# Mixing weights and two more steps of attention weights turned by DMA instead of TensorE

**Profiler page.** The page is one execution under the profiler, slowest core; times in us unless marked ns, Lnnn a source line. Parts: engine busy times, 40 slices in busy tenths (PEclk is TensorE's granted clock), DMA queues, the critical chain, the costliest instruction groups (busy, mean ns, idle before and its releaser), DMA issues.

```text
span 289.2 us, 7510 instructions; the slowest of 8 cores (284.3 to 289.2 us)
## 1 busy us (share of the span) xinstructions
PE 271.5 (94%) x2675; PEld 175.7 (61%) x2675; DVE 254.5 (88%) x696; ACT 184.6 (64%) x439; POOL 161.4 (56%) x206
## 2 busy tenths in 40 slices
PE   5969998999999999999999999999999999999980
PEld 1624685766677665576766676767756656666650
DVE  2777999979888999999999899999996899869896
ACT  1333998998999989498846679897233640326400
POOL 4399996028757598907713605595885042343572
PEclk9989999999999999999999999999999999999997
DMA  6892009302320187030640701609410000000002
GB/s 146 244 326 84 2 2 307 133 1 85 121 75 0 49 142 213 1 72 5 66 82 2 145 6 24 125 2 170 178 57 2 0 3 0 0 3 0 2 27 82
DMA packets 34821, 21.60 MB, mean 75 GB/s; under 512 B 26208, under 2 KB 32608, under 8 KB 34656
## 3 DMA queue, kind: packets, MB, share of 16 engines
q1 hardware_dynamic: 33632, 19.67, 26.7%
q10 hardware_dynamic: 1152, 1.45, 1.8%
HBM read 13.24 MB, written 1.57 MB: 51 GB/s over the span
## 4 chain that ended last, share of the span: by engine, by line
PE 80%; DVE 9%; issue 4%; DMA 3%; ACT 2%; POOL 1%; ACTq 0%; DVEq 0%
PE ps L550 33%; PE ps L556 16%; PE ps L651 11%; PE ps L624 7%; PE ps L666 6%; PE ps L611 5%; DMA beta_t<-in_beta 3%; DVE sp L833 2%; PE ps L599 1%; DVE ln_st L864 1%; PE ps L617 1%; DVE xn L885 1%; DVE xn L1037 1%; DVE xn L882 1%; DVE x_res L1042 1%
## 5 line engine op out<-in xcount | busy, mean ns | idle before, releaser
L550 PE MATMUL ps<-w,ht 128*128 128x384 f16 x432 | 74.6, 326 | 0.3 <-DVE ht L933 0.3
L695 ACT ACTIVATE sp<-sp,neg_max 128x512 f32<-128x512 f32 x96 | 68.8, 719 | 7.8 <-DVE neg_max L833 7.5
L833 DVE CUSTOM_DVE_ANT_0 sp<-ps,maskb 128x512 f32<-128x512 f32 x96 | 63.5, 684 | 0.7 <-PE ps L666 0.5
L550 PEld LDWEIGHTS ps<-w,ht 128*128 128x128 f16 x432 | 42.0, 98 | 26.8 <-issue 2.1
L1115 POOL TENSOR_TENSOR w<-hf,w 128x384 f16<-128x384 f32 x32 | 30.6, 967 | 46.6 <-ACT w L786 46.5
L556 PE MATMUL ps<-ident,sp 128*128 128x128 f32 x288 | 37.6, 276 | 0.4 <-DVE o_n L964 0.4
L711 ACT ACTIVATE pt<-ps 128x512 f32<-128x512 f32 x59 | 32.4, 596 | 7.0 <-PE ps L556 6.8
L556 PEld LDWEIGHTS ps<-ident,sp 128*128 128x128 f32 x288 | 32.0, 141 | 6.6 <-issue 3.3
L550 PE MATMUL ps<-h_t,w 128*128 128x512 f16 (+1 forms) x135 | 26.4, 349 | 2.8 <-issue 2.8
L651 PE MATMUL ps<-w,wt 128*128 128x384 f16 x144 | 26.6, 326 | 0.0
L786 ACT ACTIVATE w<-hf 128x384 f16<-128x384 f32 x32 | 16.1, 520 | 12.7 <-DVE hf L1013 12.4
(11 more groups left out here) (103 smaller groups left out, 531.1 us busy)
## 6 DMA issues: line engine op xcount, KB each, us to landing
u_sb<-in_weights SPq DMA_DIRECT2D x4, 576.0 KB, 6.8
adj_mix<-in_adj SPq DMA_DIRECT2D x2, 1024.0 KB, 5.8
row_t<-in_rows SPq DMA_DIRECT2D x1, 1920.0 KB, 10.7
adj_mix<-in_weights SPq DMA_DIRECT2D x3, 576.0 KB, 5.7
out<-x_res SPq DMA_DIRECT2D x8, 192.0 KB, 1.9
maskb<-in_adj SPq DMA_DIRECT2D x4, 256.0 KB, 8.6
maskb<-in_adj ACTq DMA_DIRECT2D x4, 256.0 KB, 2.6
pt<-in_weights SPq DMA_DIRECT2D x2, 384.0 KB, 10.7
```

The costliest lines, as they stand in the source:

```text
L550: last = nc.tensor.matmul(dst, left(c, a), right(c, b), start=(n == 0), stop=(n == len(terms) - 1))
L695: nc.scalar.activation(sp[:, r, :], sp[:, r, :], ACT.Exp, bias=neg_max[:, n:n + 1], scale=-1.0, accum_out=z_att[:, n:n + 1]).then_inc(expe ...
L833: nc.vector.tensor_tensor_reduce(sp[:, r, :], ps[:, SCORE_BANKS[n % G], :], maskb[:, t, :], -SCORE_SCALE, BIG, ALU.add, ALU.min, neg_max[: ...
```

**Timings so far.**

| | us |
|---|---|
| median of 3 runs (lowest, highest) | 288.65 (288.37, 290.95) |
| profiled execution: its time | 290.91 |
| profiled execution: span of the slowest core, of the fastest | 289.2, 284.3 |
| TensorE busy on the slowest core | 271.5 (94%) |
| VectorE | 254.5 (88%) |
| ScalarE | 184.6 (64%) |
| GpSimd | 161.4 (56%) |
| TensorE share of the chain that ended last | 80% |
| granted clock, median of die 0, of die 1 | 0.992, 0.993 |

**Task.**

```python
h = relu(layernorm(x));  x = x + attention(h, adj)      # 12 heads of 32, 512 nodes, D = 384
h = relu(layernorm(x));  x = x + mixing(h, adj)         # 2 layers

# attention, each head
scores = q @ k.T / sqrt(32) + beta * adj
probs  = softmax(where(adj > 0, scores, -9e15))
out    = probs @ v

# mixing, each layer
a     = softmax(h @ h.T / sqrt(384))
delta = a * adj
attn  = delta / (sum(delta, -1) + 1e-10)
ctx   = (attn * upper) @ hl + diag(attn) * hs + (attn * lower) @ hr   # hl, hs, hr = h @ W.T + b
h     = relu(layernorm(ctx) * g + beta)
```

**Change tried.** All 16 tiles of mixing weights are crossed. Their pass of division goes: the code for a crossed "wt", which was there but not used, lets ScalarE write the high part to `nat` with the inverse sum as its scale, VectorE the remainder with the same scalar, and a DMA transpose brings both into `wt`. The crossed steps of graph 1's attention become the 8 whose number is no multiple of 3 (32 units instead of 24), and GpSimd computes all of their remainders, where VectorE had every other one. The units that VectorE copied out of PSUM in graph 1 are now all in crossed steps. Slots, lags and the holding times by which PSUM banks are placed are all new; the diff is cut to examples of them.

```diff
--- before.py
+++ after.py
@@ -71,7 +71,8 @@
        "pr": LAYERS * MATS * T, "wt": LAYERS * T, "cx": LAYERS * T}
 
 CROSSED = {"h1": set(), "xt": set(), "wt": set(), "steps": set()}
-CROSSED["steps"] = {(1, k) for k in range(0, STEPS, 2)}
+CROSSED["steps"] = {(1, k) for k in range(STEPS) if k % 3}
+CROSSED["wt"] = {(b, k) for b in range(B) for k in range(LAYERS * T)}
...
-put("ad", 0, 35.38)
+put("ad", 0, -7.93)
...
-put("cx", 1, 137.91, 146.8, 149.11, 152.4, 222.43, 254.38, 292.68, 327.23)
+put("cx", 1, 147.6, 149.06, 150.45, 155.16, 225.91, 244.84, 260.47, 281.31)
...
-put("ad", 1, 441.03)
+put("ad", 1, 101.34)
...
-put("wt", 1, 132.23, 133.66, 136.89, 141.54, 185.65, 193.86, 218.11, 239.81)
+put("wt", 1, 126.52, 131.44, 138.88, 141.66, 169.99, 176.51, 193.67, 202.58)
...
-HELD = {"cx": 0.85, "h1": 1.16, "ot": 0.21, "pr": 1.03, "pv": 0.79, "qk": 2.07, "tu": 0.84, "u": 1.23, "v": 0.8, "wt": 1.05, "xt": 1.11}
+HELD = {"cx": 2.53, "h1": 1.53, "ot": 1.41, "pr": 2.29, "pv": 1.53, "qk": 2.96, "tu": 1.32, "u": 2.86, "v": 0.86, "wt": 5.49, "xt": 1.76}
...
@@ -250,7 +251,7 @@
 
 POOL_BLOCKS = {(0, 0), (0, 1), (0, 4), (0, 5), (0, 6), (0, 7), (1, 2), (1, 4), (1, 6), (1, 7)}
 
-POOL_LOWS = {(b, n) for b in range(B) for n in range(UNITS) if n % 2 == 0}
+POOL_LOWS = {(b, n) for b in range(B) for n in range(UNITS)}
 ```

More of the change, by code:

```diff
@@ L142 @@
[L142 to L163, removed]
@@ L164 @@
-put("wd", 1, 137.46, 137.46, 146.69, 147.02, 192.82, 211.28, 232.97, 270.55)
-put("wt", 1, 132.23, 133.66, 136.89, 141.54, 185.65, 193.86, 218.11, 239.81)
-put("xt", 1, 99.57, 109.08, 115.44, 118.93, 151.18, 155.99, 156.51, 157.36)
-LAGS = {
[11 rows of a table removed]
+put("ad", 0, -7.93)
+put("co", 0, -149.4)
+put("cx", 0, 66.77, 68.23, 70.28, 72.08, 91.71, 99.25, 99.66, 99.66)
+put("ex", 0, 58.91, 58.98, 61.55, 62.39, 81.68, 81.68, 81.68, 85.83)
+put("fo", 0, 95.85, 100.4, 111.76, 116.08)
+put("h1", 0, -188.37, -139.07, -93.77, -93.77)
@@ new lines @@
+put("la", 0, -373.32, -314.42, -307.85, -306.46, 44.83, 51.92, 51.92, 51.92, 67.83, 69.46, 72.44, 73.06, 92.91,
+    100.11, 100.68, 104.59)
+put("lb", 0, -213.51, -205.49, -189.36, -156.61, 48.75, 53.47, 53.47, 53.79, 69.78, 70.9, 73.77, 73.77, 96.38,
+    105.53, 108.16, 114.04)
+put("mk", 0, -126.24, -86.29, -78.09, -57.62)
+put("ot", 0, 11.18, 14.43, 19.72, 25.44, 29.62, 35.55, 39.34, 41.96, 41.96, 46.44, 49.57, 50.34)
+put("pr", 0, 56.22, 56.22, 59.6, 59.65, 59.65, 61.23, 61.23, 61.9, 62.09, 62.19, 63.21, 63.21, 73.25, 76.87,
+    81.37, 81.37, 82.28, 82.36, 84, 84.82, 84.82, 87.02, 87.59, 87.59)
@@ new lines @@
+put("pv", 0, 8.49, 13.33, 15.09, 17.75, 26.84, 29.72, 29.72, 40.47, 40.47, 45.46, 45.7, 49.79)
+put("qk", 0, -71.52, -55.43, -26.17, -0.35, 1.84, 11.79)
+put("rw", 0, 61.85)
+put("tu", 0, 3.47, 3.65, 4.83, 5.4, 5.62, 9.12, 9.12, 9.84, 9.84, 12.32, 12.32, 12.33, 16.29, 16.29, 16.29,
+    16.29, 18.55, 19.27, 19.27, 21.91, 21.91, 23.37, 25.77, 25.77, 28.2, 28.2, 28.2, 29.26, 29.26, 30.72,
+    30.72, 33.29, 33.87, 36.42, 36.42, 37.19, 39.06, 39.06, 41.44, 42.41, 42.41, 42.41, 44.35, 44.35, 44.9,
+    47.6, 47.6, 47.6)
@@ new lines @@
+put("u", 0, 56.86, 56.89, 57.18, 57.18, 77.57, 78.61, 80.13, 80.68)
+put("v", 0, -50.29, -46.91, -37.04, 5.29)
+put("vs", 0, -18.85, 22.44, 119.37, 119.37)
+put("wd", 0, 60.95, 63.23, 63.23, 63.23, 82.1, 82.1, 82.77, 92.2)
+put("wl", 0, -230.83, -196.69, -185.47, -169.36, -158.51, -145.45, first=3)
+put("wm", 0, -179.08, -109.73)
+put("wm", 0, -7.43, 22.58, 28.2, 30.93, 31.94, 61.12, first=3)
+put("wr", 0, -72.6, -47.99)
+put("wt", 0, 61, 63.71, 64.26, 65.21, 83.76, 83.76, 84.89, 89.49)
+put("wv", 0, -199.94)
@@ new lines @@
+put("x1", 0, -305.13)
+put("xt", 0, 53.32, 53.7, 54.62, 54.85, 70.45, 72.97, 74.65, 74.65)
+put("ad", 1, 101.34)
+put("cx", 1, 147.6, 149.06, 150.45, 155.16, 225.91, 244.84, 260.47, 281.31)
+put("en", 1, 112.9, 173.29, 190.57, 342.96, 389.15, 389.15, 394.53, 416.11)
+put("ex", 1, 126.96, 130.44, 131.72, 142.21, 167.91, 167.91, 184.77, 196.49)
+put("fo", 1, 299.31, 347.15, 384.73, 421.85)
+put("h1", 1, 14.03, 16.77, 16.77, 16.77)
+put("la", 1, -43.65, -43.51, -43.51, -43.51, 92.13, 94.99, 118.63, 118.63, 144.28, 146.2, 147.9, 151.99,
+    230.06, 242.61, 260.46, 309.57)
@@ new lines @@
+put("lb", 1, 7.43, 7.43, 7.86, 9.25, 102.5, 108.86, 120.2, 120.2, 145.86, 149.1, 149.88, 155.61, 235.2, 271.96,
+    338.21, 342.32)
+put("mk", 1, 33.2, 41.55, 43.32, 47.61)
+put("mm", 1, 37.71, 45.08, 45.08, 50.64)
+put("ot", 1, 67.63, 69.73, 69.73, 75.73, 77.43, 86.26, 89.31, 89.49, 90.21, 94.05, 111.71, 111.71)
+put("pr", 1, 122.38, 122.69, 123.78, 123.86, 123.86, 125.61, 132, 133.34, 135.93, 135.93, 137.54, 139.65,
+    158.68, 159.15, 161.44, 161.78, 163.41, 179.85, 179.85, 183.08, 183.08, 188.07, 192.9, 203.71)
@@ new lines @@
+put("pv", 1, 59.11, 65.79, 69.18, 73.82, 73.82, 80.41, 84.15, 86.86, 89.94, 89.94, 110.86, 110.86)
+put("qk", 1, 20.52, 21.35, 25.1, 32.4, 36.8, 44.08)
+put("tu", 1, 50.71, 52.03, 52.03, 52.03, 53.19, 53.19, 55.5, 55.5, 57.43, 57.43, 58.6, 58.6, 64.24, 65.06,
+    65.15, 65.15, 65.53, 65.53, 66.89, 66.89, 69.91, 70.98, 70.98, 70.98, 74.27, 74.27, 74.27, 74.27, 75.9,
+    78.96, 78.96, 79.06, 79.34, 81.88, 83.04, 83.04, 84.49, 86.18, 86.18, 87.38, 87.38, 89, 89.95, 90.31,
+    91.38, 95.05, 95.21, 96.48)
@@ L181 @@
+put("u", 1, 128.39, 128.39, 128.71, 128.71, 165.57, 165.57, 165.57, 166.23)
+put("v", 1, 48.83, 52.49, 52.75, 52.75)
+put("vs", 1, 56.1, 56.1, 59, 59)
+put("wd", 1, 137.14, 144.8, 146.66, 146.7, 190.34, 204.19, 207.4, 236.49)
+put("wt", 1, 126.52, 131.44, 138.88, 141.66, 169.99, 176.51, 193.67, 202.58)
+put("xt", 1, 107.4, 122.96, 125.24, 125.24, 153, 159.36, 159.54, 163.05)
+LAGS = {
[11 rows of a table added]
 }
-HELD = {"cx": 0.85, "h1": 1.16, "ot": 0.21, "pr": 1.03, "pv": 0.79, "qk": 2.07, "tu": 0.84, "u": 1.23, "v": 0.8, "wt": 1.05, "xt": 1.11}
+HELD = {"cx": 2.53, "h1": 1.53, "ot": 1.41, "pr": 2.29, "pv": 1.53, "qk": 2.96, "tu": 1.32, "u": 2.86, "v": 0.86, "wt": 5.49, "xt": 1.76}
```

**Predicted.** TensorE was taken to set the pace almost to the end, VectorE close behind. Of 8 us off the overlapped stretch 6 arrive, plus about 1 us off the end: 288.65 - 7 = 281.7 us, range 277.0 to 287.0.

**Outcome.** The kernel now needs 4.6% more time.

The changed kernel took 303.38 us (median) against 289.14 us before, a ratio of 1.046 (95% interval 1.038 to 1.054): 14 us slower. The medians are of all executions and the ratios of the undisturbed ones alone: one of the four after the change took 327.96 us, in a state in which the cores of one die run at a lower granted clock. The first fence is the head of the page after, with TensorE's line of the clock granted in 40 slices; the second the stretches that answer to the earlier trace rows, and two more; the third those two before.

A forecast was written before the change was run, and what follows sets the result against it.

The forecast's parts named there:

- 12 us of transposes off TensorE: Graph 1's attention and all mixing: 4.2 us from eight more crossed units, about 8 us from 16 tiles of mixing weights.
- relieved of 12 us: VectorE's net saving: 12 remainders (9.9 us) and 10 divisions (4.9 us) go, mixing-weight remainders get longer; it does not become the limit.
- 2 to 3 were forecast: VectorE's remainders of the mixing weights get somewhat longer, by an estimated 2 to 3 us in all.
- a copy about as long: The old path of a turned tile: 0.63 us on TensorE plus a similar copy, against 3.2 us for a DMA transpose.
- 6 us of 8 arrive: Overlap of graph 1's attention and graph 0's mixing: 8 us saved, 6 arrive as VectorE is nearly full and order static.
- 2 us of loss on the first of graph 1's mixing layers: DMA transpose latency, covered only by the layer's own products, loses some 2 us there and less in the second layer.
- 4 us of saved turns: Graph 1's two mixing layers: TensorE transposes no longer needed save 4 us in both, set against the latency loss.
- 1 us would be won: End of the run, graph 1's two mixing layers: saved turns less latency take about 1 us off.
- counted as even or small: Whole-run sums: ScalarE comes out about even; VectorE's longer remainders of mixing weights cost 2 to 3 us.
- The way to the other side: Strongest case for slower: one in-order queue with six buffers delays graph 1; about 292 us; slower by over 1%: chance 0.08.
- held-up attention weights: Graph 1, slower case: GpSimd remainders and queued transposes make TensorE wait 0.5 us beyond its saving for each of 8 steps.
- 3 us lost in each mixing layer: Slower case, at the end: the mixing layers lose 3 us each.

**Why the prediction was wrong.**

The prediction was 281.7 us, 7 us faster; the kernel got 14 us slower. The main cause is a thing that the prediction did not look at: the new order moved bulk loads in front of transfers that the engines wait for. Two such moves, undone one after the other with all else left as changed, take the ratio from 1.046 to 1.025 (the 1.9 MB load of the rows of biases, gains and shifts issued at 41.7 us instead of 74.9) and to 1.012 (graph 1's 1 MB adjacency load issued behind the last transposes of attention weights instead of ahead of them): 303.4, 296.5, 293.5 us. These 10 us are most of the 14, and they came with the new slots, not with the work that the change takes off TensorE or adds elsewhere.

**The work taken off: right in size.** The prediction took 12 us of transposes off TensorE. Those with `u_sb` as source, mixing weights among them, fell from 14.5 to 4.9 us busy, those of attention weights from 37.6 to 34.2, 13.0 us in all; the products with v cost 0.7 us more (7.4 in float16 and 16.8 in float32, against 5.1 and 18.4). The engine's busy time fell by 3.2 us only: its granted clock, 0.987 over the slowest core's run before, was 0.956 after, and the mixing products, which the change leaves as they were, took 3.1 us more (47.9 against 44.8); the rest of the difference was not taken apart. VectorE was to be relieved of 12 us and its busy time fell by 4.7: the removed remainders (9.9), divisions (4.9) and one copy (0.7) were worth 15.5 us and the new remainders of mixing weights cost 3.2 more than the old, where 2 to 3 were forecast, but instructions that the change does not touch got slower. One of them, after the change:

```profile
L991 DVE CUSTOM_DVE_ANT_0 diag_dump<-u_sb,ident 128x128 f32<-128x128 f32 x16 | 6.2, 389 | 0.0
```

It took 284 ns on average before, 389 ns after. Two of the 16 make the difference, with 1.26 and 1.01 us; a GpSimd instruction ran beside both. One reading was off without consequence: beside a turn of 0.63 us the prediction set "a copy about as long" from a row that shows ScalarE's division (0.72 us); VectorE's pass out of PSUM took 0.68 us.

**What of it arrives: wrong.** The step was that 6 us of 8 arrive in the stretch where graph 1's attention and graph 0's mixing overlap. By medians over the cores, from the first to the last scores of graph 1, 1.3 us arrived (102.2 to 100.9), and 3.8 us once the rows load was out of the way (98.4). The forecast came from busy time alone; that the crossed weights (those turned by DMA) must come through ScalarE, GpSimd, one queue and a landing before TensorE may use them was left out. How much of the missing 2 us that is was not tested. What is gained there was then paid at its end: from the last scores to the last product with v took 13.6 us before, 18.5 after, 17.9 with both loads moved. Of that remaining 4.3 us, 2.6 come back in the next part. So with both loads moved, graph 1's first h times h in the mixing ends only about 1 us earlier than before the change (-0.1 + 1.4 - 3.9 + 4.3 - 2.6 = -0.9): what was saved in the stretch was lost again around it. GpSimd, with 32 remainders in place of 12, is not the main cause: cutting its last 12 remainders to a quarter of their columns moved the time by 0.4 us (296.5 to 296.1). Giving half of them to VectorE did not help either (306.0 us against 303.4).

**The loads: missing.** The change moved the slots of the rows load and of both adjacency loads, and the sum had no term for them. The gap between the two graphs' scores went from 6.0 to 11.9 us: VectorE waited 6.0 us for a mask tile whose load shared the DMA engines with 2.9 MB of bulk, TensorE idled 5.4 us behind it, and its granted clock from 80 to 100 us was 0.83, a mean of its two levels, 2.4 GHz (1.00) and 1.2; the scores that ended the idle time took 1.47 us where such a group took 0.83 us before. With the rows load away, and graph 0's adjacency load still there, the mask tiles landed in 3.1 us instead of 7.0. The Trainium skill, DMA: Bandwidth & Descriptors, section Issuing engines are not separate DMA queues, states that transfers started by different engines run on the same 16 DMA engines and interleave; the mask load, issued by ScalarE, was held up by loads that SyncE had issued, and the trace agrees. A load held up is a wait only for who stands behind it in time: moved to 60.4 us, the same rows load left the mask alone and held up a weight load instead, for 6.3 us, and the kernel took 303.7 us. At 41.7 us nothing that was needed soon stood behind it, and 7 us came back.

**The latency at the end: a loss, but larger, and by another wait.** The prediction put 2 us of loss on the first of graph 1's mixing layers and less on the second, for the 3.2 us until a DMA transpose lands, and 4 us of saved turns against it, so that 1 us would be won. With both loads moved the two layers take 2.6 and 1.0 us more before their first mixing products, although the transposes are gone, and the parts between are no shorter. That is 3.6 us lost where 1 was to be won, and it is about the whole of what is left, 293.5 against 289.9 us. The wait is not the one that was priced. On every core, after the change as with both loads moved, TensorE waits 2.2 us and 2.1 us before these products for GpSimd's float16 remainder of a projection; before the change no wait in this part is over 0.35 us. No landing of a transpose is in the chain of waits of the two layers: with both loads moved, on the slowest core, the first tile landed at 231.4 us, GpSimd's remainder was done at 235.4 and the product began at 235.6. In that chain ScalarE's high part (0.72 us) and VectorE's remainder (0.92 us) of mixing weights stand ahead of the projection's own split, pieces of work that the prediction had counted as even or small because it summed them over the whole run. This is read from the chain; no run changed the order of these pieces, so how much another order would win back is open.

A landing can hold these layers, in an order not made for it: crossing graph 1's 8 tiles alone in the old order took 306.4 us, 17 us slower, with four landings of 3.0 to 3.3 us in the chain that ended last and one wait of TensorE of 6.3 us for a landing.

**The way to the other side.** The prediction's strongest case for slower, 292 us, named held-up attention weights (half a microsecond for each of 8 steps) and 3 us lost in each mixing layer; added up with the 4 us of saved turns, its terms give 294.7. Transposes held up in the queue and slower mixing layers both came, but it named neither the loads nor the wait for the projections. Its chance of slower, 0.08, was too low for a change that replaced every slot of a static order in which, as the runs show, either part of the change alone costs 15 to 17 us: the attention part alone in the old order took 304.2 us, graph 1's mixing weights alone 306.4.

What stays open: why TensorE's way to the last product is 4.3 us longer with both loads moved. Most of it is one wait, 3.1 to 3.5 us on every core, for VectorE's layer norm of graph 1's tiles (`xn`), where the kernel before waits 0.5 us at most in this part; it is there in the changed kernel and stayed when either load was moved. Which of the new slots makes the layer norm late was not tested. Cutting GpSimd's last remainders to a quarter shortened that way by 1.3 us; half of them on VectorE made it longer, and so did the last step turned on TensorE again, in an order not made for that. Whether a free choice of the loads' slots would bring the kernel below 289 us was not tried; the slot of graph 0's adjacency load was left as changed in all runs.

**What to carry to other kernels.**

When a change rewrites a static order, go through the bulk loads first: for each, note its size, its old and new time of issue, and the next small transfer that an engine waits for within the time it takes to land. Busy time taken off the fullest engine says little of the gain where the order is new: here 12 us less work came with 14 us more time. In a stretch with nothing to interleave, look for each new piece of work at what stands behind it in its engine's order, and not only at how long its result takes to land. And when moving a suspect does not help, look where the stall went before acquitting it.

**What was not expected of the hardware.**

The second DMA transpose issued behind a 1 MB load stayed in the queue for 3.25 us, in another run 4.80 us, where its neighbours took 1.23 to 1.26 us, and the last three transposes then landed after a median of 5.3 us instead of 3.3. It did so on every core (2.2 to 3.8 us in the first of these runs), and on none with the load behind (1.25 to 1.29 us). Elsewhere in that run single transposes took up to 2.6 us. So a load costs not only who waits for data but also the queue that issues the next transposes. VectorE's 128x128 reduction of the diagonal took 389 ns on average after the change and 284 before, with the same operands: over the eight cores, all 80 after the change that had no GpSimd instruction beside them took 282 to 288 ns, and all that took longer, up to 1.26 us, had one.
